# Bias and rows of x as full identity matmuls in the sum of a graph-and-mixing layer

### What is the reference?

```python
x = x + gnn(xn, edge_index, W, a_src, a_dst) + mix(xn, Wqkv, Wout, bout)   # the join
# mix ends in:  einsum('bnf,cf->bnc', out, Wout) + bout
x = x + ffn(layernorm(x), gate_w, gate_b, w1, b1, w2, b2, gamma, beta)      # top 2 of 16 experts
```

### Which lines change?

The bias is loaded into all 128 partitions (`bout_bc`) instead of into one. The one-row matmul that put it into the bank becomes a matmul of the identity with `bout_bc`, and a second identity matmul adds the tile's rows of x in the same bank. VectorE's addition of x and its two waits go, and the step counts fall from three to two a tile.

```diff
-                bout_row = tmp("bout_row", [1, C])
+                bout_bc = tmp("bout_bc", [P, C])
...
-                        sp.dma_start(bout_row[:, :], bout.rearrange("(a b) -> a b", a=1)).then_inc(js_in, 16)
+                        sp.dma_start(bout_bc[:, :], bout.partition_broadcast(P)).then_inc(js_in, 16)
...
-                            pe.matmul(bank[b][:, 0:C], ones[0:1, :], bout_row[:, :], start=True, stop=False)
+                            pe.matmul(bank[b][:, 0:C], ident[:, :], bout_bc[:, :], start=True, stop=False)
+                            pe.matmul(bank[b][:, 0:C], ident[:, :], x_t[:, i, :], start=False, stop=False)
                             for c in range(2):
                                 m = pe.matmul(bank[b][:, 0:C], xnT_t[:, i, c * P:(c + 1) * P], mixG[:, c, :], start=False, stop=c == 1)
...
-                                steps.at(first + join * 3 * G)
+                                steps.at(first + join * 2 * G)
...
-                                    dve.wait_ge(jn_dve, steps.base + (3 * i + 1))
-                                    dve.wait_ge(x_got[i], 32 * join + 32)
-                                    steps.go(dve.tensor_tensor(gat[:, b, :], gat[:, b, :], x_t[:, i, :], ALU.add))
                                     dve.wait_ge(mixed, t + 1)
-                                    dve.wait_ge(jn_dve, steps.base + (3 * i + 2))
+                                    dve.wait_ge(jn_dve, steps.base + (2 * i + 1))
                                     dve.tensor_tensor(rows, gat[:, b, :], bank[b][:, 0:C], ALU.add).then_inc(x1_ready, 1)
...
-                            dve.wait_ge(jn_dve, first + (g + 1) * 3 * G)
+                            dve.wait_ge(jn_dve, first + (g + 1) * 2 * G)
```

### Where does the old version spend its time?

The page is one execution under the profiler, slowest core; times in us unless marked ns, Lnnn a source line. Parts: engine busy times, 40 slices in busy tenths (PEclk is TensorE's granted clock), DMA queues, the critical chain, the costliest instruction groups (busy, mean ns, idle before and its releaser), DMA issues. The chain is left out here.

```text
span 1952.5 us, 34129 instructions
## 1 busy us (share of the span) xinstructions
PE 1502.4 (77%) x9524; PEld 1179.8 (60%) x9524; DVE 900.0 (46%) x2154; ACT 543.6 (28%) x1442; POOL 997.3 (51%) x992
## 2 busy tenths in 40 slices
PE   1840888888887999999998887882699999999100
PEld 1630554444455887777777465561599999999100
DVE  6479434444445655555551545543122222222488
ACT  0455322222222333332321023233133333333100
POOL 1434777777777778787876023435133333332000
PEclk7875999999998999999999555555799999999655
DMA  9515666666665554445545332334656487764442
GB/s 329 167 61 195 171 168 168 171 172 175 173 170 152 139 135 133 135 133 138 137 133 134 104 92 81 121 108 117 204 182 227 156 277 239 265 219 156 151 160 84
DMA packets 179411, 313.85 MB, mean 161 GB/s; under 512 B 22961, under 2 KB 119285, under 8 KB 178956
## 3 DMA queue, kind: packets, MB, share of 16 engines
q0 software_dynamic: 51168, 154.61, 28.5%
q1 hardware_dynamic: 125804, 156.17, 24.6%
q10 hardware_dynamic: 2400, 2.62, 0.4%
HBM read 315.86 MB, written 60.78 MB: 193 GB/s over the span
## 5 line engine op out<-in xcount | busy, mean ns | idle before, releaser
L775 POOL DMA_INDIRECT got<-table,idx x627 | 681.8, 1087 | 217.0 <-issue 147.4
L877 PE MATMUL bank<-got,onehot 128*128 128x264 bf16 x1881 | 298.2, 280 | 81.0 <-DMA got<-table,idx 78.4
L925 PE MATMUL bank<-region,kvz 128*128 128x264 bf16 x2352 | 305.9, 275 | 0.0
L877 PEld LDWEIGHTS bank<-got,onehot 128*128 128x128 bf16 x1881 | 170.8, 99 | 175.0 <-DMA got<-table,idx 115.9
L1907 POOL DMA_INDIRECT moe_d<-region,goal x114 | 112.2, 984 | 292.0 <-DVE region L1887 288.6
L925 PEld LDWEIGHTS bank<-region,kvz 128*128 128x128 bf16 x2352 | 226.6, 98 | 28.4
L1862 ACT ACTIVATE region<-bank,b1T 128x128 f32<-128x128 f32 x456 | 130.4, 368 | 335.9 <-PE bank L1818 335.9
L808 ACT CAST kvz<-bank 128x392 bf16<-128x392 f32 x256 | 124.5, 486 | 293.5 <-PE bank L914 292.0
L1887 DVE TENSOR_TENSOR region<-bank,b_bc 128x256 f32<-128x256 f32 x114 | 48.4, 425 | 330.3 <-PE bank L1828 330.3
L1531 POOL DMA_INDIRECT slots_x<-region,slot x98 | 98.3, 1003 | 192.7 <-issue 96.6
L886 PE MATMUL bank<-kvz,region 128*128 128x512 f32 x392 | 183.0, 611 | 0.4
(11 more groups left out here) (277 smaller groups left out, 2006.3 us busy)
## 6 DMA issues: line engine op xcount, KB each, us to landing
region<-in_L_ffn_w SPq DMA_DIRECT2D x116, 512.0 KB
kvz<-in_L_ffn_w SPq DMA_DIRECT2D x112, 512.0 KB
region<-slots_x SPq DMA_DIRECT2D x114, 128.5 KB, 3.5
region<-xnT_d SPq DMA_DIRECT2D x98, 128.0 KB, 2.4
region<-moe_d SPq DMA_DIRECT2D x6, 1792.0 KB, 7.6
got<-table,idx POOLq DMA_INDIRECT x627, 3.2
table<-region SPq DMA_DIRECT2D x7, 1386.0 KB
xnT_d<-region SPq DMA_DIRECT2D x49, 128.0 KB
```

What stands on the lines that cost most here:

```text
L775: pool.indirect_dma_start(got[:, i, :, :].rearrange("p q c -> p (q c)"), None, table, bass.IndirectOffsetOnAxis(ap=idx[:, u, i:i + 1], axis=0)
L877: m = pe.matmul(bank[u][:, 0:ROW], onehot[:, i, :], got[:, i, q, :], start=i == 0 and q == 0, stop=i == SLICES - 1 and q == PARTS - 1)
L925: m = pe.matmul(bank[4 + u][:, 0:ROW], pair_counts[u][:, t, :], parts[:, t, q, :], start=t == 0 and q == 0, stop=t == TILES - 1 and q == P ...
```

### How long did it take before?

| | us |
|---|---|
| median of 3 runs | 1948.43 (1946.64 to 1949.23) |
| profiled execution, time | 1953.98 |
| profiled execution, span | 1952.5 |
| TensorE matmul busy | 1502.4 |
| VectorE busy | 900.0 |
| ScalarE busy | 543.6 |
| GpSimd busy | 997.3 |
| the join, first to last bias matmul | 1080.4 to 1310.9 |

### Did it help?

Change in run time: -3.6%.

| | before | after |
|---|---|---|
| median, us | 1948.83 | 1877.05 (1875.81 to 1879.54, 4 runs) |
| ratio to before, 95% interval | | 0.9635 (0.9619 to 0.9652) |
| span of the profiled execution, us | 1952.5 | 1878.0 |
| matmul records, their busy time | 9524, 1502.4 us | 9622, 1428.0 us |
| join: first bias matmul to last join addition | 233.3 us | 163.7 us |

The join is timed from start to start. The kernel is 72 us faster. 69.6 us of that lie between the first bias matmul of the join and its last addition. TensorE has 98 records more and is busy 74 us less: the same records run faster.

What follows compares the result with a forecast made beforehand. The prediction took TensorE, at 1.2 GHz, to bound the join. Six groups at 6.3 us each, 38 in all, plus 8 from the opening run made 46 us off: 1902 us, range 1868 to 1965.

Steps and rivals of the forecast that it cites:

- opening run: Join's first nine products: each takes at most 1.15 + 2.08 us and will take half as long, 8 us off.
- the addition taken from VectorE buys nothing by itself: Join: TensorE sets the pace, so removing VectorE's addition, 0.42 us a tile, gains nothing by itself.
- at the old clock a tile would grow by 0.6 us: Join tile at 1.2 GHz: four full-height records replace two one-row ones, up to 0.93 us more, estimate 0.6.
- the one-row matmul and the pause behind it keep the clock low: Join: these hold TensorE at 1.2 GHz; full matmuls back to back give 2.4 GHz, a tile 2.4 us instead of 4.33.
- the price of a group: Each of six groups in the join, 36.9 us long, was to lose 6.3 us, 38 in all.
- From the first transpose of a group to its statistics: Part of each group: 23.3 us fall to some 16, with 3 us given back for the clock falling in idle.
- From the statistics to the next transpose: Other part of each group: 13.6 us lose 2, as two slow products stand in it.
- The way to a slower kernel: Join: clock stays at 1.2 GHz, 49 tiles pay 0.6 us each, 1978 us; slower by over 0.2% had chance 0.20.

### Why was the prediction right in its cause and short in its size?

The prediction said 1902 us (1868 to 1965), 46 us off; the kernel takes 1877.05 us, 72 us off.

**The main cause.** In the join TensorE sets the pace, and before the change, with a bias matmul of one row, its clock stood at 1.2 GHz all through it. With all 128 rows named it runs mostly at 2.4 GHz, and the 49 tiles of the join take 163.7 instead of 233.3 us. A bias matmul that differs from the old one only in naming 128 rows, 127 of them zero, brings the kernel to 0.9584 of before; one of 64 rows leaves it at 0.9968 with the clock at 0.50 nearly throughout. The Trainium skill ("TensorE: Matmul & The Clock Gate", "What's actually happening") calls the throttled state the default and says that activity releases it; the traces agree for both directions, 0.50 in the 6.5 us after an idle stretch of 5.29 us and 0.98 in the 15 us behind them. But records that cover the time are not enough: before the change they covered 25 of 25 us at a clock of 0.50.

In the changed kernel the whole gain is the clock's: a product in the opening run took 3.54 us while still at 1.2 GHz and 1.73 at 2.4, where one took 3.15 before. Where only the bias is made full-height, part of the gain comes without the clock: in the kernel with 127 zero rows a tile took 2.56 us at 1.2 GHz, as the two pauses at the changes of height are gone, and 1.30 at 2.4 GHz.

**That the addition taken from VectorE buys nothing by itself: right.** TensorE was busy 33.40 of 34 us, VectorE half of that. With the full-height bias alone and the addition kept the kernel is at 0.9586 (0.9558 to 0.9614), against 0.9635 (0.9619 to 0.9652) for the whole change. The move of x to TensorE costs time here: a tile takes 2.34 instead of 1.92 us inside a group, and the join 163.7 instead of 153.7 us.

**That at the old clock a tile would grow by 0.6 us: too much, and it did not matter.** Four full-height records replace two short ones and the pauses on both sides of them, of which the forecast counted one. The first product of the changed kernel, still at 1.2 GHz, took 3.54 us (1078.59 to 1082.13) where one took 3.15 before: 0.39 us.

**That the one-row matmul and the pause behind it keep the clock low: the height yes, the pause not by itself.** With a pause put back by a tiny one-row matmul behind the full-height one the clock was 0.81 and the kernel 0.967 of before. Whether the pause adds to the effect of a low matmul stays open. A strict form, that any one-row matmul a tile keeps the clock low, is wrong as well: with x on TensorE and the one-row bias kept, the clock rose in some stretches (2.73 us a tile) and not in others (5.18 us), and the kernel took 1922.11 us.

**The sum: the step that failed is the price of a group.** It was forecast to fall from 36.9 us by 6.3 us, the same in six groups.
- From the first transpose of a group to its statistics: forecast 23.3 to 16 us, plus 3 us for a clock that falls between groups, so 19. Measured 17.1 us (1172.55 to 1189.62). The first group, in which the clock does not fall, took 13.1 us (1097.77 to 1110.82), so the 16 was too high. Of the 4.0 us between the two groups TensorE waited 0.73 for VectorE; the other 3.3 come with the low clock, near the 3 forecast.
- From the statistics to the next transpose: forecast 2 us less. Measured 13.6 to 9.9 us, 3.7 less: the gates ahead of the choice and the two products ahead of the ranking matmul both run at the high clock, and VectorE's waits for them fell from 1.86 and 2.41 us to 0.29 us and none. These are the two places, before and after:

```profile
1169.87 0.28 DVE L1621 TENSOR_TENSOR logits<-bank,gate_b_bc 128x112 f32<-128x112 f32 x1 [1.86 <-PE bank L1436]
...
1176.66 0.28 DVE L1651 TENSOR_TENSOR place<-bank,carry 128x112 f32<-128x112 f32 x1 [2.41 <-PE bank L1446]
```

```profile
1163.10 0.28 DVE L1619 TENSOR_TENSOR logits<-bank,gate_b_bc 128x112 f32<-128x112 f32 x1 [0.29 <-PE bank L1437]
...
1167.39 0.27 DVE L1649 TENSOR_TENSOR place<-bank,carry 128x112 f32<-128x112 f32 x1
```

- The last five of the six groups together went from 184.0 to 133.2 us, 50.8 less where 31.5 were forecast. The first, which has no clock to lose and no choice of experts before it ends, fell from 27.1 to 15.4 us, 11.7 less where 6.3 were forecast; the 36.9 us were never its length.
- The opening run up to its statistics fell from 23.9 to 16.8 us, 7.1 less where 8 were forecast. The 8 does not follow from its own terms: nine products, each at most 3.23 us and halved, would save up to 14.5. That it came close is luck. The seven products up to the statistics took 3.54, 2.71 and then 1.73 us each, because the clock rose only during the second, and the last two of the nine fall into the first group.

The last two points add up to 69.6 us, all but 2 us of the measured gain.

**The way to a slower kernel, a clock that stays at 1.2 GHz: it did not come.** The idle ends of the groups and the narrow gate matmuls did not prevent the rise. Behind an idle end, 5.29 us of TensorE here, the clock was down again, once in each group but the first.

### What carries over to other kernels?

Where TensorE sets the pace and its granted clock is 0.50 although its records cover the stretch, look at the height of the matmuls: a bias matmul with one row takes as long as one with all rows, makes the weight loads on both sides of it wait, and can keep the whole stretch at half the clock. Name all 128 rows, with zeros if nothing else is there, before adding anything else. Once the clock is up, count both engines again: moving VectorE's addition to TensorE cost 0.42 us a tile where TensorE was still the slower of the two.

### What did the runs show of the hardware?

- At 1.2 GHz a record of 256 columns takes the same with 1 row (median 694 ns) as with 64 rows (696 ns), and the pair of records of a bias matmul took 1.22 us with one row before, and with 128 rows in the changed kernel 1.22 us behind a wait and 1.06 inside a run of full-height ones. The Trainium skill ("TensorE: Matmul & The Clock Gate", "Why this matters for your kernels") says that a single matmul of 32 rows takes as long as one of 128; these rows agree in kind, though none has 32 rows.
- Behind a matmul of 1 or 64 rows the weight loads of the next full-height matmul stood idle 0.65 us at 1.2 GHz, and so did those of the one-row matmul behind a full-height one. From bias matmul to product it was 1.15 us at 1.2 GHz with one row; with 128 rows it was 0.85 us at 1.2 GHz and 0.44 at 2.4.
- The rows that an instruction names weigh in the clock, whatever they hold: the kernel is at 0.9584 of before with ones and a bias of 127 zero rows, at 0.9586 with the identity and the bias in every row.
- With x added on TensorE and the one-row bias kept, the clock was not decided by the loop alone: in one execution the same loop ran one group at 2.73 us a tile and another at 5.18. What tips it was not tried.
